# Attention maxima from 64 rows of the array, two pieces side by side, in a transformer tower on one core

## The chip, the cores and the metric

The kernel runs on one core of a Trainium2 chip. The metric is device time of the whole program in microseconds (us), the median of several runs, lower being better.

## The reference, cut to what matters

A batch is 2048 tokens of 64 values; there are eight batches. Around the part that changes, each batch is gathered from a table, normalised, sent through causal attention with one head, normalised again and sent through a routed MLP.

```
h = table[:, 192:256][x]                       # 8 x 2048 x 64, f32
h = h + attention(layernorm(h))
h = h + mlp(layernorm(h))                      # 16 experts, route_id per 64 tokens, 3 ReLU stages

attention:  q = [c_q Wqc, rope(c_q Wqr)],  k = [c_kv Wkc, rope(c_kv Wkr)],  v = c_kv Wv
            wei = softmax(causal(q k^T / 8));  out = wei v
```

The softmax needs a maximum for each query (any number near it does, as long as it is the same for the whole row).

## The kernel before, in words

**Stages.** Five engine programs run side by side, written as one software pipeline. Iteration `b` (from -1 to 8) has 20 steps (`NS`). In iteration `b` the attention of batch `b` runs, the next batch is prepared (normalised, projected, turned) and the MLP of batch `b - 1` runs. Iterations 1 to 6 have all three and are alike.

**Rounded and rest parts.** Queries and keys are split into a rounded high part and the rest (low part). `QKh` is the high part of one block of 512 tokens, with queries in partitions 0 to 63 and keys in 64 to 127. It has two buffers, one for even and one for odd blocks. `QKl` is the low part in the same layout. SyncE copies from them with DMAs into whole-batch tiles: `K1` is [high key; low key], `Q1` is [high query; high query], `K2` and `Q2` hold what is left. A score matmul over `K1` and `Q1` (L692) and one over `K2` and `Q2` (L693) then add up to the full product, already less the row's maximum, which stands in one row of `Q2`.

**Maxima.** They must be known before the scores. The 2048 x 2048 lower triangle is cut into 40 pieces (`NM`) of 128 queries by up to 512 keys. A piece is one float32r matmul on TensorE, `Q1` by `K1` over all 128 rows of the array (L766), into one bank of PSUM. VectorE then takes the maximum of each row of that bank (L989 for a whole bank, L986 for one that the diagonal cuts, which is masked on the way), and sends `m_free`. 

**Banks of the pieces.** A piece goes to bank `M`, or borrows a bank of `S`. `S` has two tiles of two banks each, the scores of step `s` use `S[s % 2]`, and a piece of step `s` may borrow `S[(s + 1) % 2]`. In the steps with two or more pieces the first half of them (rounded up) borrows. A piece in `M` waits until VectorE has read the piece before it in `M`. The scores of step `s + 1` wait in `scores` until VectorE has read the **last borrowed piece** of step `s`.

**The order in a step on TensorE** is written by hand: 4 score matmuls; at point 0 the first half of the step's pieces, with transposes and projections of the next batch (`turn`) behind the first of them, and then an attention or MLP stage (`mlp`); at point 1 the two value matmuls of two steps before (`values`, L711), the other half of the pieces with `turn`, and a stage again. Steps have 1, 2, 3 or no pieces: in iterations 1 to 6 five steps have one (0, 1, 3, 9, 12), seven have two (2, 4, 5, 6, 13, 16, 18), seven have three (7, 8, 11, 14, 15, 17, 19). Iteration 0 has 3 in most of its first ten steps and two in steps 4 and 9; three steps of iteration -1 have four.

**Shapes on the array.** The scores, the old pieces, transposes and MLP use the array 128 rows by 128 columns. The value matmuls have 64 columns each: the two of a step go to the two column halves of the array and write the two halves of bank `Y`. They read float32, which the trace shows as two records a matmul.

Of the kernel before, what the change touches and what calls it, by code (L numbers as in the profile page):

```python
# [14 lines left out]
P = 128  # L15
D = 64
# [115 lines left out]
def tower_kernel(nc, ids, table, consts, rope, small, wi, wo, wr, ws, brt, bst, bi, bo, route, out):  # L132
# [3 lines left out]
    with ExitStack() as ctx:  # L136
# [37 lines left out]
        XT = sb("XT", [P, QB // 2])  # L174
        QK = sb("QK", [P, TPB, P])
        rt = sb("rt", [P, 2, TPB, 2, ROPE])
        QKh = [sb(f"QKh{n}", [P, QB], F32R) for n in range(2)]
        QKl = [sb(f"QKl{n}", [P, QB], F32R) for n in range(2)]
        K1 = [sb(f"K1{n}", [P, SEQ], F32R) for n in range(2)]
        K2 = [sb(f"K2{n}", [P, SEQ], F32R) for n in range(2)]  # L180
# [139 lines left out]
        def borrowed(b, s):  # L320

            todo = pieces(b, s)
            return todo[:(len(todo) + 1) // 2] if len(todo) > 1 else []

        first_banks = [S[1][:, 0:QB], S[1][:, QB:2 * QB], M[:, :], S[0][:, 0:QB], S[0][:, QB:2 * QB]]

# [49 lines left out]
        def _(sp):  # L376
# [15 lines left out]
            def step(b, par, s):  # L392
                attends, before, prepares, _ = on(b)
                if is_it(b, 0) and 5 <= s < 9:
                    e = slice(4 * (s - 5), 4 * (s - 5) + 4)
                    sp.dma_start(experts[:, e, 0:2 * HID], wr[:, e, :]).then_inc(load2, 16)
                if is_it(b, 0) and s == 9:
                    sp.dma_start(experts[:, 0:N_EXPERTS, 2 * HID:EW], brt).then_inc(load2, 16)
                if s == 0 and is_it(b, 1):
                    sp.wait_ge(ready, 4)  # L400
                if s == 13 and prepares:
                    if b < 1:
                        for c in range(BLOCKS):
                            sp.wait_ge(rows_q[b + 1][c], 16 * TPB)
                    else:
                        sp.wait_ge(*rows_in(b + 1))
                    if due(b):
                        sp.wait_ge(h1b_ready, b)
                    sp.dma_start(H1[1 - par][:, :, :], G[1 - par][:, :, :]).then_inc(hres_in, 16)
                for (k, c, nb) in t_events(b, s):  # L410
                    cols, q = slice(QB * c, QB * c + QB), nb % 2
                    if k == "qkT":
                        high, low = QKh[c % 2], QKl[c % 2]
                        sp.wait_ge(qk_high, 4 * nb + c + 1)
                        for dst, src in ((K1[q][0:D, cols], high[D:P, :]), (Q1[q][0:D, cols], high[0:D, :]),
                                         (Q1[q][D:P, cols], high[0:D, :]), (K2[q][0:D, cols], high[D:P, :])):
                            sp.dma_start(dst.bitcast(F32), src.bitcast(F32)).then_inc(dup[c % 2], 16)
                        sp.wait_ge(qk_low, 4 * nb + c + 1)
                        for dst, src in ((K1[q][D:P, cols], low[D:P, :]), (Q2[q][0:D, cols], low[0:D, :])):
                            sp.dma_start(dst.bitcast(F32), src.bitcast(F32)).then_inc(dup[c % 2], 16)  # L420
                    if k == "mT":
                        sp.wait_ge(t_free, t_before("mT", c, nb)[0] + 1)
                        sp.dma_start(Q2[q][D:D + 1, cols].bitcast(F32), mrow[:, :].bitcast(F32)).then_inc(mrow_in, 16)
                for (ev, _, k, c) in f_events(b):
                    if k == "x2T" and s == ev - 2 and before:
                        if is_last(b):
                            if c == 2:
                                sp.wait_ge(hres_in, 16 * BATCH)
                        elif c >= 2:
                            sp.wait_ge(f_free, f_at("mlp1", c - 2, b) + 1)  # L430

                        for r in range(2):
                            e = sp.value_load(route_e[0:1, bass.ds(8 * (b - 1) + 2 * c + r, 1)],
                                              min_val=0, max_val=N_EXPERTS)
                            sp.dma_start(mlp_buffers(c, b)[3][:, r, :], experts[:, bass.ds(e, 1), :].rearrange(
                                "p a n -> p (a n)")).then_inc(w_in[c % 2], 16)
                    if k == "out" and s == ev and before:
                        if is_last(b):
                            sp.wait_ge(o_free, c + 1)
                        else:  # L440
                            sp.wait_ge(f_free, f_at("out", c, b) + 1)
                        sp.dma_start(out_v[bass.ds(b - 1, 1), :, TPB * c:TPB * c + TPB, :].rearrange(
                            "a p t d -> (a p) t d"), O[c % 2][:, :, :]).then_inc(out_dma[c % 2], 16)
# [135 lines left out]
        def _(act):  # L579
# [9 lines left out]
            def step(b, par, s):  # L589
# [12 lines left out]
                for point in range(2):  # L602
                    lb, _, ls = lagging(b, par, s, LAG)
                    if point == 1 and exists(lb) and ls in LAST:

                        act.wait_ge(p_used, NS * lb + ls + 1)
                        nc.scalar.activation(YS[:, :], Y[:, :], ACT.Copy).then_inc(y_free, 1)
                    for (k, c, nb) in t_events(b, s, point):
                        act.wait_ge(t_full, T_INDEX[k, c, nb] + 1)
                        if k == "xT":  # L610
                            ins = nc.scalar.activation(XT[:, :], t_bank(k, c, nb)[:, 0:QB // 2], ACT.Copy)
                        if k == "proj":
                            ins = nc.scalar.activation(QK[:, :, :].rearrange("p t n -> p (t n)"), t_bank(k, c, nb)[:, :], ACT.Copy)  # L613
                        if k == "qkT":
                            if due(96 * (2 * nb + c // 2)):
                                act.wait_ge(dup[c % 2], 96 * (2 * nb + c // 2))
                            ins = nc.scalar.activation(QKh[c % 2][:, :], t_bank(k, c, nb)[:, :], ACT.Copy)  # L617
                        if k == "mT":
                            if due(16 * (4 * nb + c)):
                                act.wait_ge(mrow_in, 16 * (4 * nb + c))  # L620
                            ins = nc.scalar.activation(mrow[:, :], t_bank(k, c, nb)[0:TPB, 0:P], ACT.Copy, scale=-1.0)
                        ins.then_inc(qk_high if k == "qkT" else t_free, 1)
                    for (ev, pt, k, c) in f_events(b):
                        if pt != point or ev != s or not before or k in ("attn", "out"):
                            continue
                        act.wait_ge(f_full, f_at(k, c, b) + 1)
                        bank, x2t, h, w = mlp_buffers(c, b)
                        if k == "x2T":
                            ins = nc.scalar.activation(x2t, bank, ACT.Copy)
                        if k == "in":  # L630
                            ins = relu(h, bank, bi_sb[:, 0:1])
                        if k in ("mlp0", "mlp1"):
                            layer = int(k[3])
                            for r in range(2):
                                cols = slice(ROUTED * r, ROUTED * r + ROUTED)
                                ins = relu(h[:, cols], bank[:, cols],
                                           w[:, r, 2 * HID + layer:2 * HID + layer + 1])
                        ins.then_inc(f_free, 1)
# [26 lines left out]
        def _(pe):  # L665
# [79 lines left out]
                    ins = nc.tensor.transpose(bank[0:TPB, 0:P], nm[c % 2][:, :], ident)  # L745
                ins.then_inc(t_full, 1)

            def piece(n, nb, q, b, s):

                t, g = PIECES[n]  # L750
                c = t // TPB
# [10 lines left out]
                else:  # L762
                    pe.wait_ge(m_free, NM_OPEN)
                w = min(QB, P * (t + 1) - QB * g)
                wide = max(w, 2 * P)
                nc.tensor.matmul(bank[:, 0:wide], Q1[q][:, P * t:P * t + P], K1[q][:, QB * g:QB * g + wide],  # L766
                                 start=True, stop=True).then_inc(m_full, 1)

            def mlp(k, c, b):
# [40 lines left out]
            def step(b, par, s):  # L810
# [9 lines left out]
                for point in range(2):  # L820
# [2 lines left out]
                        if exists(lb):  # L823
                            values(lb, lpar, ls)
                    now = todo[half:] if point else todo[:half]
                    if now:
                        piece(*now.pop(0), b, s)
                    for (k, c, nb) in t_events(b, s, point):
                        turn(k, c, nb, nb % 2)
                    for one in now:  # L830
                        piece(*one, b, s)
                    for (ev, pt, k, c) in f_events(b):
                        if pt == point and ev == s and (attends if k == "attn" and c < NF0 else before):
                            mlp(k, c, b)
# [3 lines left out]
        def _(dve):  # L838
# [156 lines left out]
            def step(b, par, s):  # L995
# [39 lines left out]
                for point in range(2):  # L1035
# [5 lines left out]
                    for (k, c, nb) in t_events(b, s, point):  # L1041
                        if k == "qkT":
                            dve.wait_ge(qk_high, 4 * nb + c + 1)
                            v.tensor_tensor(QKl[c % 2][:, :], t_bank(k, c, nb)[:, :],  # L1044
                                            QKh[c % 2][:, :].bitcast(F32), ALU.subtract).then_inc(qk_low, 1)
                    for (ev, pt, k, c) in f_events(b):
                        if pt != point or ev != s:
                            continue
# [92 lines left out]
```

## Time and profile before

| | |
|---|---|
| median of 3 runs | 666.08 us (665.94 to 667.02) |
| the profiled execution | 667.13 us |
| its span | 665.4 us |
| mean granted TensorE clock | 0.979 of 2.4 GHz |
| busy share PE / DVE / ACT / POOL | 90% / 53% / 50% / 49% |

The page has TensorE as PE and its weight loads as PEld, VectorE as DVE, ScalarE as ACT, GpSimd as POOL, and SyncE's DMA queue as SPq. In a timeline a row is one instruction, or several alike merged (x4), with start and duration in us. The duration of a matmul record includes its way through the array, so rows that follow each other overlap, and the distance from start to start is what a matmul occupies. A bracket gives idle time before a row and what ended it.

### The profile page before, as it was taken

To read this page: it belongs to the slowest core of one execution; us is meant where nothing else is said; L and a number is where in the kernel's file an instruction comes from. 1 tells how busy PE (TensorE), PEld (TensorE's weight loads), DVE (VectorE), ACT (ScalarE), POOL (GpSimd) and SP (SyncE) were. 2 spreads that over 40 slices of the span, in tenths; PEclk is the share of its full clock that TensorE was granted. 3 is DMA by queue.
4 is the path that set the end of the run, shared out by engine and by line. 5 is a ranking of instruction groups with operands and counts; after the bars stand their busy time and mean duration, and the time that the engine had idled before them with its cause. 6 is when DMAs were issued, how large, how long until landed. Compare 5 with 4: busy or idle time off the path is not lost.

```text
span 665.4 us, 9281 instructions
## 1 busy us (share of the span) xinstructions
PE 599.5 (90%) x2926; PEld 380.7 (57%) x2926; DVE 354.6 (53%) x800; ACT 335.3 (50%) x541; POOL 328.3 (49%) x419
## 2 busy tenths in 40 slices
PE   0477889799999999999999999999999999999937
PEld 0354444455666576665666566656665566645526
DVE  4577767664456635664457535663557444651141
ACT  5122344255664565455654566456545565456525
POOL 5775452568526753578346752677255310241120
PEclk9998899799999999999999999999999999999969
DMA  6553555005520345114521453124510542001011
GB/s 84 69 134 77 141 100 133 3 9 137 133 63 15 73 135 121 19 36 114 135 64 10 97 152 78 20 60 96 146 45 1 127 127 56 25 17 49 17 64 32
DMA packets 52722, 50.16 MB, mean 75 GB/s; under 512 B 26115, under 2 KB 37187, under 8 KB 52675
## 3 DMA queue, kind: packets, MB, share of 16 engines
q1 hardware_dynamic: 48578, 45.37, 24.5%
q0 software_dynamic: 4096, 4.20, 7.5%
q8 instruction: 24, 0.39, 0.2%
q14 instruction: 24, 0.19, 0.1%
HBM read 7.47 MB, written 4.19 MB: 18 GB/s over the span
## 4 chain that ended last, share of the span: by engine, by line
PE 83%; DVE 7%; issue 5%; POOL 2%; ACT 1%; DVEq 1%; DMA 1%; POOLq 0%
PE Y L711 19%; PE S L692 10%; PE S L693 9%; PE M L766 8%; PE F L801 8%; PE S L766 5%; PE T L737 4%; PE F L806 4%; PE F L781 4%; PE T L742 2%; PE F L789 2%; POOL G L476 1%; DVE pm L989 1%; PE F L792 1%; DVE M L986 1%
## 5 line engine op out<-in xcount | busy, mean ns | idle before, releaser
L600 ACT ACTIVATE prob<-S 128x1024 f32<-128x1024 f32 (+2 forms) x160 | 143.4, 896 | 144.1 <-PE S L693 142.3
L711 PE MATMUL Y<-prob,X 128*64 128x512 f32 (+3 forms) x640 | 160.9, 559 | 0.0
L692 PE MATMUL S<-Q,K 128*128 128x512 f32 (+1 forms) x320 | 129.4, 408 | 13.0 <-issue 7.8
L476 POOL DMA_INDIRECT G<-in_table,rows_all x128 | 126.4, 988 | 29.3 <-issue 24.7
L693 PE MATMUL S<-Q,K 128*128 128x512 f32 (+1 forms) x320 | 116.7, 369 | 0.0
L989 DVE TENSOR_REDUCE pm<-M 128x1 f32<-128x512 f32 x88 | 60.7, 690 | 65.5 <-PE M L766 65.1
L989 DVE TENSOR_REDUCE pm<-S 128x1 f32<-128x512 f32 x104 | 70.5, 687 | 40.2 <-PE S L766 40.0
L692 PEld LDWEIGHTS S<-Q,K 128*128 128x128 f32 x320 | 60.9, 190 | 35.8 <-issue 22.5
L502 POOL TENSOR_TENSOR stat<-stat,lnc 128x16 f32<-128x16 f32 (+1 forms) x45 | 47.9, 1064 | 62.4 <-DVE stat L969 25.2
L766 PEld LDWEIGHTS M<-K,Q 128*128 128x128 f32 x145 | 27.7, 191 | 85.1 <-issue 41.1
L766 PE MATMUL M<-K,Q 128*128 128x512 f32 (+2 forms) x145 | 68.8, 474 | 0.3 <-DVE pm L989 0.3
L587 ACT ACTIVATE hid<-F,wexp 128x256 f32<-128x256 f32 x112 | 47.0, 471 | 39.6 <-PE F L801 39.4
L693 PEld LDWEIGHTS S<-Q,K 128*128 128x128 f32 x320 | 61.1, 191 | 8.5
L766 PE MATMUL S<-K,Q 128*128 128x512 f32 (+2 forms) x175 | 64.7, 400 | 0.0
L986 DVE CUSTOM_DVE_ANT_0 M<-M,edge_q 128x512 f32<-128x512 f32 (+3 forms) x57 | 33.7, 591 | 48.7 <-PE M L766 48.0
L801 PE MATMUL F<-hid,wexp 128*128 128x256 f32 x224 | 58.9, 385 | 0.2
L517 POOL TENSOR_SCALAR_AFFINE_SELECT prob<-prob 128x256 f32<-128x256 f32 x64 | 26.5, 414 | 63.5 <-ACT prob L600 63.0
L711 PEld LDWEIGHTS Y<-prob,X 128*64 128x64 f32 x640 | 32.1, 136 | 36.6 <-issue 30.4
L550 POOL TENSOR_TENSOR rt<-QK,rope_sb 128x64 f32<-128x64 f32 x56 | 18.4, 351 | 66.4 <-ACT QK L613 66.3
L801 PEld LDWEIGHTS F<-hid,wexp 128*128 128x128 f32 x224 | 39.4, 189 | 9.8 <-ACT hid L587 4.1
L986 DVE CUSTOM_DVE_ANT_0 S<-S,edge_q 128x256 f32<-128x256 f32 (+3 forms) x71 | 29.9, 421 | 25.8 <-PE S L766 25.8
L1044 DVE TENSOR_TENSOR QKl<-T,QKh 128x512 fp32r<-128x512 f32 x31 | 21.4, 692 | 33.2 <-ACT QKh L617 33.2
(146 smaller groups left out, 829.0 us busy)
## 6 DMA issues: line engine op xcount, KB each, us to landing
K<-QKh SPq DMA_DIRECT2D x64, 128.0 KB, 2.3
Q<-QKh SPq DMA_DIRECT2D x64, 128.0 KB, 2.4
wexp<-experts SPq DMA_DIRECT2D x60, 129.0 KB, 2.9
K<-QKl SPq DMA_DIRECT2D x32, 128.0 KB, 2.4
Q<-QKl SPq DMA_DIRECT2D x32, 128.0 KB, 2.6
H<-G SPq DMA_DIRECT2D x8, 512.0 KB, 3.2
out<-O SPq DMA_DIRECT2D x32, 128.0 KB, 2.0
G<-in_table,rows_all POOLq DMA_INDIRECT x128, 3.4
```

The costliest lines, as they stand in the source:

```text
L476: nc.gpsimd.indirect_dma_start(out=G[nb % 2][:, t, :], out_offset=None, in_=table_rows, in_offset=bass.IndirectOffsetOnAxis(ap=rows_all[:, ...
L502: ins = p.tensor_tensor(st[:, row + 1, tiles], st[:, row, tiles], lnc[:, row - 2:row - 1].broadcast_to([P, tiles.stop - tiles.start]), op)
L587: return nc.scalar.activation(dst, src, ACT.Relu, bias=bias)
L600: nc.scalar.activation(prob[s % PBUF][:, first:end], S[s % 2][:, first:end], ACT.Exp).then_inc(p_ready, 1)
L692: nc.tensor.matmul(dst, K1[par][:, ks], Q1[par][:, qs], start=True, stop=False)
L693: ins = nc.tensor.matmul(dst, K2[par][:, ks], Q2[par][:, qs], start=False, stop=True)
L711: ins = nc.tensor.matmul(Y[D * half:D * half + D, q0:q0 + w], X[par][:, part[0], :], prob[s % PBUF][:, col:col + w], start=first and not ( ...
L737: ins = nc.tensor.matmul(bank[:, 2 * P * j:2 * P * j + 2 * P], XT[:, P * j:P * j + P], wqk[:, :, :].rearrange("p a n -> p (a n)"), start=T ...
L766: nc.tensor.matmul(bank[:, 0:wide], Q1[q][:, P * t:P * t + P], K1[q][:, QB * g:QB * g + wide], start=True, stop=True).then_inc(m_full, 1)
L801: ins = nc.tensor.matmul(bank[:, cols], w[:, r, HID * layer:HID * layer + HID], h[:, cols], start=True, stop=True)
L986: nc.vector.tensor_tensor_reduce(bank, bank, edge_q[:, QB - w:QB], 1.0, -KEEP, ALU.add, ALU.max, top).then_inc(m_free, 1)
L989: nc.vector.tensor_reduce(top, bank, AX.X, ALU.max).then_inc(m_free, 1)
```

## The change

A piece becomes the product of high queries and high keys alone, over 64 rows of the array. The pieces of one half step are numbered 0 and 1. Piece 0 reads `Q1` and `K1` in partitions 0 to 63, piece 1 reads `Q1` and `QKh` in partitions 64 to 127. All pieces of a point are issued before `turn`. The first two pieces of a step with two or more now both borrow, so a step with two pieces puts none in `M`. `QKh` is kept for a whole batch, two batches deep. VectorE, which writes `QKl`, takes over a wait that ScalarE had alone.

```diff
-        QKh = [sb(f"QKh{n}", [P, QB], F32R) for n in range(2)]
+        QKh = [sb(f"QKh{n}", [P, SEQ], F32R) for n in range(2)]
...
             todo = pieces(b, s)
-            return todo[:(len(todo) + 1) // 2] if len(todo) > 1 else []
+            return todo[:2] if len(todo) > 1 else []
...
                     if k == "qkT":
-                        high, low = QKh[c % 2], QKl[c % 2]
+                        high, low = QKh[q][:, cols], QKl[c % 2]
...
                         if k == "qkT":
-                            if due(96 * (2 * nb + c // 2)):
+                            if nb > 1:
+                                act.wait_ge(m_free, NM * (nb - 1))
                                 act.wait_ge(dup[c % 2], 96 * (2 * nb + c // 2))
-                            ins = nc.scalar.activation(QKh[c % 2][:, :], t_bank(k, c, nb)[:, :], ACT.Copy)
+                            ins = nc.scalar.activation(QKh[nb % 2][:, QB * c:QB * c + QB], t_bank(k, c, nb)[:, :], ACT.Copy)
...
-            def piece(n, nb, q, b, s):
+            def piece(row, n, nb, q, b, s):
...
-                nc.tensor.matmul(bank[:, 0:wide], Q1[q][:, P * t:P * t + P], K1[q][:, QB * g:QB * g + wide],
+                rows = slice(D * row, D * row + D)
+                keys = (QKh if row else K1)[q][rows, QB * g:QB * g + wide]
+                nc.tensor.matmul(bank[:, 0:wide], Q1[q][rows, P * t:P * t + P], keys,
                                  start=True, stop=True).then_inc(m_full, 1)
...
                     now = todo[half:] if point else todo[:half]
-                    if now:
-                        piece(*now.pop(0), b, s)
+                    for row, one in enumerate(now):
+                        piece(row, *one, b, s)
                     for (k, c, nb) in t_events(b, s, point):
                         turn(k, c, nb, nb % 2)
-                    for one in now:
-                        piece(*one, b, s)
...
                             dve.wait_ge(qk_high, 4 * nb + c + 1)
+                            if due(96 * (2 * nb + c // 2)):
+                                dve.wait_ge(dup[c % 2], 96 * (2 * nb + c // 2))
                             v.tensor_tensor(QKl[c % 2][:, :], t_bank(k, c, nb)[:, :],
-                                            QKh[c % 2][:, :].bitcast(F32), ALU.subtract).then_inc(qk_low, 1)
+                                            QKh[nb % 2][:, QB * c:QB * c + QB].bitcast(F32),
+                                            ALU.subtract).then_inc(qk_low, 1)
```

## Rows read from the trace of the kernel before

**Rows 1.** The page: busy times of the engines, and PE in 40 slices.
```profile
PE 599.5 (90%) x2926; PEld 380.7 (57%) x2926; DVE 354.6 (53%) x800; ACT 335.3 (50%) x541; POOL 328.3 (49%) x419
...
PE   0477889799999999999999999999999999999937
```

**Rows 2.** Windows of 73 us in the middle: busy time and count of each engine.
```profile
160.00:233.00 73.00, 72.01 (x366) 46.20 (x365) 39.67 (x85) 40.88 (x67) 43.15 (x55) 1.00 0.34 80
...
379.00:452.00 73.00, 72.00 (x367) 46.26 (x365) 39.88 (x85) 40.84 (x67) 43.05 (x54) 1.00 0.34 80
```

**Rows 3.** Timeline of PE, 312 to 330 us: start, duration, line, output, shape.
```profile
312.51 0.40 PE L693 MATMUL S<-Q,K 128*128 128x512 f32 x1
312.75 0.39 PE L766 MATMUL M<-K,Q 128*128 128x512 f32 x1
312.98 0.43 PE L792 MATMUL F<-X2T,wi_h 128*128 128x512 f32 x1
313.25 0.40 PE L793 MATMUL F<-X2T,wi_l 128*128 128x512 f32 x1
313.58 1.07 PE L711 MATMUL Y<-prob,X 128*64 128x512 f32 x4
...
326.26 1.03 PE L806 MATMUL F<-wo_sb,hid 128*128 128x96 f32 x8
327.22 1.08 PE L711 MATMUL Y<-prob,X 128*64 128x512 f32 x4
328.23 0.50 PE L766 MATMUL M<-K,Q 128*128 128x512 f32 x1
328.57 0.39 PE L792 MATMUL F<-X2T,wi_h 128*128 128x512 f32 x1
328.80 0.40 PE L793 MATMUL F<-X2T,wi_l 128*128 128x512 f32 x1
```

**Rows 4.** Timeline of PE, 306 to 312 us.
```profile
305.44 0.60 PE L711 MATMUL Y<-prob,X 128*64 128x512 f32 x2
305.96 0.66 PE L742 MATMUL T<-ident_keep,QK 128*128 128x128 f32 x4
306.38 0.48 PE L792 MATMUL F<-X2T,wi_h 128*128 128x512 f32 x1
```

**Rows 5.** Chain of work, 299 to 315 us: start, us, engine and line.
```profile
305.03 1.01 PE Y L711 x4
...
311.12 0.86 PE F L801 x4
```

**Rows 6.** Timeline of all engines, 300 to 306 us.
```profile
300.00 0.50 PE L766 MATMUL M<-K,Q 128*128 128x512 f32 x1
...
300.54 0.69 DVE L989 TENSOR_REDUCE pm<-M 128x1 f32<-128x512 f32 x1 [0.24 <-PE M L766]
...
301.28 0.19 PEld L766 LDWEIGHTS M<-K,Q 128*128 128x128 f32 x1 [0.28 <-DVE pm L989]
301.28 0.50 PE L766 MATMUL M<-K,Q 128*128 128x512 f32 x1
...
301.71 1.08 PE L711 MATMUL Y<-prob,X 128*64 128x512 f32 x4
```

**Rows 7.** Timeline of PE in iteration 0, with idle time in brackets.
```profile
70.63 0.38 PE L766 MATMUL M<-K,Q 128*128 128x256 f32 x1
73.23 0.47 PE L692 MATMUL S<-Q,K 128*128 128x512 f32 x1 [2.21 <-DVE pm L989]
```

**Rows 8.** The costliest groups: the masked reduction in a borrowed bank.
```profile
L986 DVE CUSTOM_DVE_ANT_0 S<-S,edge_q 128x256 f32<-128x256 f32 (+3 forms) x71 | 29.9, 421 | 25.8 <-PE S L766 25.8
```

**Rows 9.** ScalarE's copy into QKh, L617: durations, and what ended idle time before it.
```profile
L617 ACT ACTIVATE QKh<-T x31: 589/598/601, 25.0 to 552.1; 128x512 fp32r<-128x512 f32 x31
L617 ACT ACTIVATE QKh<-F x1: 597/597/597, 31.4 to 31.4; 128x512 fp32r<-128x512 f32 x1
its engine sat idle before it (us, times) until:
  PE T L742: 20.1, 24
  PE F L742: 2.2, 1
```

**Rows 10.** The view of L766, all pieces: idle time of PE's records and of weight loads before them.
```profile
L766 PE MATMUL M<-K,Q x145: 276/497/796, 37.7 to 591.0; 128*128 128x512 f32 x118, 128*128 128x384 f32 x16, 128*128 128x256 f32 x11
its engine sat idle before it (us, times) until:
  issue: 41.1, 54
  DVE pm L989: 29.1, 49
  DVE pm L986: 14.8, 19
```

## The prediction

> **What bounds the kernel now.** I read the page first. PE is busy 90% of the span, and in the slices it is full from the sixth to the third from the end, while the other engines are near half [rows 1]. Windows of one iteration each come next: in 73 us PE is busy for 72.0, five windows in a row alike within 0.1 us, with DVE at 40 and ACT at 41, all at a granted clock of 1.00 [rows 2]. So an iteration is a full queue of matmuls, nothing else comes near, and what the change adds to that queue is added to the time, unless it falls into a wait. The third view is PE's timeline, where the question is how far apart the starts of two matmuls lie, and on what that depends.
>
> Among full-array matmuls the distance is the columns alone: a 512-column piece starts 0.24 us after the L693 before it, and the next matmul 0.23 us after the piece [rows 3]. At the value matmuls it isn't. L793 to L711 is 0.33 instead of 0.23 us: 0.10 more. On the way back the last pass of the value matmuls starts at 305.44 and the next full matmul at 305.96, 0.52 us later [rows 4], where 512 columns of such a pass take 0.43 (a 256-column pass takes 0.86 / 4 = 0.215 in the chain [rows 5]): 0.09 more. And the first full matmul behind the value matmuls holds the next one up: 328.23 to 328.57 is 0.34 instead of 0.23, 0.11 more, since its own weights were not loaded ahead [rows 3]. **Going from one shape of the array to another therefore costs 0.10 us when the new shape comes, and about 0.10 more behind its first matmul: 0.20 together.** The kernel before has two changes of shape a step, 320 in all (160 times `values`, in and out).
>
> **Part 1, changes of shape: +64 us.** I write out the order that the TensorE program gives, before and after, and count where the shape of a matmul differs from that of the one before it. Leaving out iteration -1, where PE mostly waits, the change puts 250 groups of half-row pieces into that order, 33 in each of iterations 1 to 6. Each is entered once. Entries into the column halves stay 160. Entries into the full array go from 160 to 265 (where a half-row group meets the value matmuls, one change serves both), 46 or 48 more changes an iteration in total. Entering half rows: 250 x 0.20 = 50 us. Entering the full array: before, 127 entries begin with a piece or a score (0.20 each) and 33 with a transpose or an f32 stage. Four short transposes behind a change start over 0.42 us [rows 4], hardly more than their 4 x 0.108 of a full stream, so for those 33 I take 0.15, between 0.10 and 0.20. That is 30.4 us. After, 70 begin with a score and 195 otherwise: 43.2 us. The difference is 13. 50 + 13, and 1 for the four groups of iteration -1: 64. Lower bound: 0.10 each for 355 changes, 36 us. Upper bound: 0.21 each, 75 us. No row shows half rows in a stream, so that they pay what column halves pay is the choice here; it is the nearest row.
>
> The Trainium skill says the same in general (TensorEngine Tiling (Array Packing), Key Properties): changing the tiling mode drains the engine, while changing the tile within a mode doesn't. That speaks against this change. The rows of the value matmuls agree, with 0.10 us. If the rule holds for rows as for columns, the sum stands as made; if it doesn't, it is the first rival below.
>
> **Part 2, a new wait: +26 us.** In a step with two pieces the second is issued at point 1. Before, it went to `M`. Now it borrows, and is the last borrowed piece, so the next step's scores wait until DVE has read it. The price is in the trace, where two pieces in `M` follow each other: the piece starts at 300.00, its reduction at 300.54, and takes 0.69; the weights of the next piece load at 301.28 [rows 6]. 1.28 us from start to release. Without the wait the scores would come 0.43 us behind the piece (301.28 to 301.71, the first of its shape with a change behind it [rows 6]), so 0.85 us of PE stands still where nothing lies between. Nothing lies between in steps 2, 4, 5 and 6 of iterations 1 to 7: 28 x 0.85 = 23.8 us. In steps 13, 16 and 18 of iterations 1 to 6 an output stage (0.96 less 0.10 for the change of shape behind it [rows 3]) or an MLP stage (0.86 [rows 5]) covers it. In iteration 0 the MLP stages are missing: steps 4 (a small transpose ahead of the scores, 0.65), 13 (short piece, reduction 0.42 [rows 8], four transposes between: 0.2), 16 (four transposes, 0.4) and 18 (nothing, 0.85) make 2.1. Together 26. That the scores do wait on a reduction is seen once before, 2.21 us in iteration 0 [rows 7]. Queued behind the waiting scores is all of PE; ACT's exponentials come later by as much, and the value matmuls two steps on don't notice, since PE itself is late. Bounds: 0.6 us each (17) if the half-row piece ends sooner, 1.0 each (30).
>
> **Part 3, pairs side by side: -10 us.** Only a point with two pieces makes a pair: 7 in each of iterations 1 to 6, 13 in iteration 0, 2 in iteration 7, 57 in all. The shorter one of each hides: 2560 columns an iteration, 10.2 times 512 in iteration 0 and twice 512 in iteration 7, 42 times 512 in all, at 0.24 us each [rows 3]: 10 us. The row for it is the pair in column halves: two matmuls of 512 columns in 1.01 us, where 256 columns in the full array take 0.86 / 2 = 0.43, so one of 512 would take 0.86 and two 1.72 [rows 5]. Bounds: 0 (they run one after another) and -10. The other 194 single pieces take what they took, since 64 rows stream the same columns.
>
> **Part 4, what costs nothing.** `QKh` for a whole batch: the same copies and DMAs, from other addresses. ScalarE never waited there for a DMA, only for TensorE's transposes [rows 9], so dropping that wait for batches 0 and 1 gives nothing, and VectorE, which takes it over, finds it met; behind its wait stand reductions, but the DMAs of the block two before are many steps old. The new `m_free` wait is for maxima finished before the previous iteration's half. That `turn` stands behind both pieces delays a transpose by one piece, 0.2 us, in a queue that is full anyway. Seven pieces an iteration leave `M`: three follow-ups in `M` wait up to 0.06 us now (301.28 above is one), which gives back 0.3 us an iteration at the very most. In iteration -1 twelve pieces stand before the transposes that they used to enclose: -1 to +2. I put 0 for all of it.
>
> **Sum.** 64 + 26 - 10 = +80, on the profiled execution's 667.1 us: 747. The median before is 1.0 below that execution, so **746 us**.
>
> **Rivals.** *Half rows change shape for free* (rows are only masked, or the small matmuls run in the full array's shape). Then part 1 is 0, the wait of part 2 grows to 1.28 - 0.11 - 0.23 = 0.94 us, 28 x 0.94 + 3 = 29, and pairs give 10 if they overlap: 685, or 695 if not. For it: no row shows half rows; against: the value matmuls differ in columns alone and pay. *The pairs run one after another*: 756. For it: pieces are float32r, the value matmuls float32. *The wait is covered*: 666 + 54 = 720, if DVE reads a half-row piece so early, or the order hides it. *Faster*: half-row pieces overlap with the full matmuls around them, as the two value matmuls do with each other. If every one of 308 pieces took only its issue, 0.02 us, that would be -65 against part 2's 29, hence 630; it decides from 0.09 us saved for each piece (29 / 308). Weight loads before pieces stood idle 44 us for DVE and 41 for nothing visible [rows 10], which looks like room, but the starts of the matmuls lie 0.24 us apart at pieces as elsewhere [rows 3]: that idle time is loads ahead of their turn. 
>
> **How the numbers follow.** The forecast as summed: 0.64. Pairs in series: 0.11. Wait covered: 0.06. Free change of shape: 0.14. Faster by overlap: 0.03, and 0.02 that parts of both make it even. A measurement of this kernel can tell about 0.2% from no change, 1.3 us. The forecast's own range takes part 1 from 48 (0.13 to 0.14 a change) to 75, part 2 from 17 to 30: 721 to 768. To hold 8 in 10 the range reaches down into the free change of shape, to 692, where those cases with pairs in series lie, and up to 772 for a high price together with pairs in series. Slower 0.95, same 0.02, faster 0.03.
>
> **What would show it.** Right: an iteration lasts about 84 us instead of 73; a piece starts 0.33 behind a score and the matmul behind a lone piece 0.43 behind it; the two pieces of a pair start within some hundredths; behind steps 2, 4, 5 and 6 the scores wait for DVE L989 and start 1.28 us behind the piece. Wrong: pieces 0.23 us from both neighbours (free change), pair starts 0.2 us apart (series), no idle time ahead of L692 (covered). A granted clock that falls below 1.00 in the middle, because PE stands still more often, would make the whole forecast too low: it was 1.00 in all five windows [rows 2].

## The result: 738.1 us, 10.7% slower

The changed kernel takes 738.1 us (median, 736.12 to 738.85) where the kernel before takes 666.55 beside it: ratio 1.1065, interval 1.1028 to 1.1102. The forecast was 746, range 692 to 772.

The profiled execution has a span of 737.1 us. Windows of one iteration, now 82.8 us long, are again all alike (busy time and count of PE, PEld, DVE, ACT, POOL, then granted clock, DMA share, GB/s):

```profile
182.00:264.80 82.80, 78.84 (x366) 44.67 (x365) 39.69 (x86) 41.00 (x68) 42.50 (x55) 1.00 0.30 71
...
430.40:513.20 82.80, 78.82 (x367) 44.64 (x365) 39.76 (x86) 41.04 (x68) 42.53 (x55) 1.00 0.30 71
```

Beside [rows 2] the work is the same: 366 matmuls, DVE at 40 us, the clock at 1.00. An iteration is 9.7 us longer (73.1 before, from start to start), where about 11 were forecast. PE's busy time grew by 6.8 us, and 4.0 us of the window is not busy at all, where it was 1.0. Both parts are seen in PE's timeline of the changed kernel, over steps 5 to 9 of an iteration. (Lines have moved a little: L693 and L694 are the scores, L769 the pieces, L712 the value matmuls, L738 the projection, L990 the reduction.)

```profile
323.51 1.07 PE L712 MATMUL Y<-prob,X 128*64 128x512 f32 x4
324.51 0.50 PE L769 MATMUL S<-K,Q 64*128 64x512 f32 x1
325.89 0.47 PE L693 MATMUL S<-Q,K 128*128 128x512 f32 x1 [0.88 <-DVE pm L990]
326.19 0.39 PE L694 MATMUL S<-Q,K 128*128 128x512 f32 x1
326.42 0.39 PE L693 MATMUL S<-Q,K 128*128 128x512 f32 x1
326.65 0.40 PE L694 MATMUL S<-Q,K 128*128 128x512 f32 x1
326.98 0.50 PE L769 MATMUL S<-K,Q 64*128 64x512 f32 x1
326.98 0.50 PE L769 MATMUL S<-QKh,Q 64*128 64x512 f32 x1
327.41 0.44 PE L735 MATMUL T<-ident_keep,X 128*128 128x128 f32 x2
...
333.76 0.50 PE L769 MATMUL M<-K,Q 64*128 64x512 f32 x1
334.19 0.50 PE L693 MATMUL S<-Q,K 128*128 128x512 f32 x1
334.52 0.39 PE L694 MATMUL S<-Q,K 128*128 128x512 f32 x1
334.75 0.39 PE L693 MATMUL S<-Q,K 128*128 128x512 f32 x1
334.97 0.39 PE L694 MATMUL S<-Q,K 128*128 128x512 f32 x1
335.29 0.50 PE L769 MATMUL M<-K,Q 64*128 64x512 f32 x1
335.72 1.08 PE L712 MATMUL Y<-prob,X 128*64 128x512 f32 x4
```

Read the starts. A score to a half-row piece is 0.33 us (326.65 to 326.98), where [rows 3] had 0.24 to a piece over all rows. A lone half-row piece to the next matmul is 0.43 (333.76 to 334.19, 335.29 to 335.72) instead of 0.23, and the score matmul behind it holds the next one 0.33 (334.19 to 334.52). The two pieces of a pair start together, and the next matmul comes 0.43 behind both: the second is free. Before all that, step 6 begins 1.38 us behind the piece of step 5, with PE idle for 0.88. The same place in the timeline of all engines shows the reduction between:

```profile
324.51 0.50 PE L769 MATMUL S<-K,Q 64*128 64x512 f32 x1
325.05 0.69 DVE L990 TENSOR_REDUCE pm<-S 128x1 f32<-128x512 f32 x1 [0.94 <-PE S L769]
...
325.86 0.19 PEld L693 LDWEIGHTS S<-Q,K 128*128 128x128 f32 x1 [1.16 <-issue]
```

It is the pattern of [rows 6], now between a piece and the scores: 0.54 us to the reduction and 0.69 for it, as there. From the reduction's end to the weights of the waiting matmul it is 0.12 us, where [rows 6] has 0.05. In the view of waits the line of it tops the list for the first time (engine line waited for: us in total, times, longest):

```profile
PE S L693 <- DVE pm L990: 28.7, 29, 3.6
```

### The profile page after: what moved, and what is told of

The parts are those of the page before. It is cut to its first block, busy times and chain, and to the rows that moved or that the text cites. A ratio compares the mean times of both kernels' runs of the same rounds, so it can differ in the third digit from the quotient of the medians.

```text
span 737.1 us, 9305 instructions
## 1 busy us (share of the span) xinstructions
PE 651.6 (88%) x2926; PEld 368.1 (50%) x2926; DVE 356.2 (48%) x800; ACT 335.5 (46%) x541; POOL 324.6 (44%) x419
## 4 chain that ended last, share of the span: by engine, by line
PE 82%; DVE 8%; issue 5%; POOL 2%; ACT 2%; DVEq 1%; DMA 1%; POOLq 0%
PE Y L712 18%; PE S L693 11%; PE S L694 9%; PE S L769 9%; PE F L804 7%; PE M L769 5%; PE T L738 5%; PE F L809 4%; PE F L784 4%; DVE pm L990 3%; PE T L743 3%; PE F L792 2%; PE F L795 1%; PE T L735 1%; POOL G L476 1%
## 5 line engine op out<-in xcount | busy, mean ns | idle before, releaser
L693 PE MATMUL S<-Q,K 128*128 128x512 f32 (+1 forms) x320 | 133.5, 421 | 37.7 <-DVE pm L990 28.7
L712 PE MATMUL Y<-prob,X 128*64 128x512 f32 (+3 forms) x640 | 161.4, 561 | 0.0
L990 DVE TENSOR_REDUCE pm<-S 128x1 f32<-128x512 f32 x147 | 99.5, 688 | 108.2 <-PE S L769 107.0
L694 PE MATMUL S<-Q,K 128*128 128x512 f32 (+1 forms) x320 | 117.8, 372 | 0.0
L693 PEld LDWEIGHTS S<-Q,K 128*128 128x128 f32 x320 | 61.4, 192 | 70.3 <-issue 56.6
L769 PE MATMUL S<-K,Q 64*128 64x512 f32 (+2 forms) x164 | 78.2, 478 | 0.0
L769 PEld LDWEIGHTS S<-K,Q 64*128 64x128 f32 x164 | 30.8, 189 | 73.2 <-issue 60.3
L694 PEld LDWEIGHTS S<-Q,K 128*128 128x128 f32 x320 | 61.8, 193 | 7.1
L804 PE MATMUL F<-hid,wexp 128*128 128x256 f32 x224 | 60.8, 394 | 0.2
L987 DVE CUSTOM_DVE_ANT_0 M<-M,edge_q 128x512 f32<-128x512 f32 (+3 forms) x49 | 30.8, 629 | 51.2 <-PE M L769 50.9
L987 DVE CUSTOM_DVE_ANT_0 S<-S,edge_q 128x256 f32<-128x256 f32 (+3 forms) x79 | 32.3, 417 | 39.2 <-PE S L769 39.1
L990 DVE TENSOR_REDUCE pm<-M 128x1 f32<-128x512 f32 x45 | 31.0, 689 | 41.5 <-PE M L769 41.3
L712 PEld LDWEIGHTS Y<-prob,X 128*64 128x64 f32 x640 | 32.2, 136 | 34.6 <-issue 26.9
L769 PE MATMUL M<-K,Q 64*128 64x512 f32 (+2 forms) x93 | 46.0, 494 | 0.2 <-DVE pm L987 0.2
L769 PEld LDWEIGHTS M<-K,Q 64*128 64x128 f32 x93 | 17.4, 187 | 54.0 <-issue 27.0
```

The lines of the kernel that those rows point to most:

```text
L693: nc.tensor.matmul(dst, K1[par][:, ks], Q1[par][:, qs], start=True, stop=False)
L694: ins = nc.tensor.matmul(dst, K2[par][:, ks], Q2[par][:, qs], start=False, stop=True)
L712: ins = nc.tensor.matmul(Y[D * half:D * half + D, q0:q0 + w], X[par][:, part[0], :], prob[s % PBUF][:, col:col + w], start=first and not ( ...
L769: nc.tensor.matmul(bank[:, 0:wide], Q1[q][rows, P * t:P * t + P], keys, start=True, stop=True).then_inc(m_full, 1)
L804: ins = nc.tensor.matmul(bank[:, cols], w[:, r, HID * layer:HID * layer + HID], h[:, cols], start=True, stop=True)
L987: nc.vector.tensor_tensor_reduce(bank, bank, edge_q[:, QB - w:QB], 1.0, -KEEP, ALU.add, ALU.max, top).then_inc(m_free, 1)
```

## The experiments

Ratios are to the kernel before, timed beside each version on the same chip. Where a text gives the length of an iteration, it is the median of six, iterations 1 to 6, in the profiled execution, from one start of the matmul at L704 (which runs once in each; L705 or L702 in other versions) to the next.

**e1: the old rule for borrowing.** Takes the new wait away and leaves the rest.

```diff
-            return todo[:2] if len(todo) > 1 else []
+            return todo[:(len(todo) + 1) // 2] if len(todo) > 1 else []
```

> The changed kernel with the old rule for borrowing (the first half of a step's pieces, rounded up), so that in steps with two pieces the second goes to bank M again. Theory (changes of shape and a new wait add, pairs take off): the wait of 26 us goes, 738 - 26 = 712 us. Rival 1 (the changes of shape cost nothing, the whole loss is the wait): at or below 667. Rival 2 (the wait is covered, the loss is all changes of shape): 738.

Measured 712.6 us, ratio 1.070 (1.066 to 1.075). The wait is worth 738.1 - 712.6 = 25.5 us. PE's wait for DVE before the scores is down to what iteration 0 has anyway:

```profile
PE S L693 <- DVE pm L990: 4.6, 5, 2.0
```

**e2: pieces over all 128 rows, new borrowing.** No half-row shape anywhere.

```diff
-                rows = slice(D * row, D * row + D)
-                keys = (QKh if row else K1)[q][rows, QB * g:QB * g + wide]
+                rows = slice(0, P)
+                keys = K1[q][rows, QB * g:QB * g + wide]
```

> The changed kernel with each piece over all 128 rows again (queries Q1 by K1 with high and low keys), everything else as changed: no half-row shape, no pairs, but the wait of the scores for the second borrowed piece. Theory: 666 + 29 = 695 us (without a change of shape behind the piece the wait is 0.94 us long, 28 times, and 3 for iteration 0). Rival 1: 738. Rival 2: 666.

Measured 694.7 us, ratio 1.044 (1.039 to 1.048). The wait alone already makes the kernel slower. That 694.7 meets the expected 695 is luck: two misses of the same size cancel, as e4 below shows: the base is lower and the wait is dearer than assumed. Its timeline shows the gap with the old shape of piece:

```profile
304.15 0.49 PE L769 MATMUL S<-K,Q 128*128 128x512 f32 x1
305.52 0.47 PE L693 MATMUL S<-Q,K 128*128 128x512 f32 x1 [0.87 <-DVE pm L990]
```

1.37 us again. As release to release is the same with 64 and with 128 rows, the wait isn't a matter of the shape.

**e3: all pieces in the lower row half.** `piece(0, *one, b, s)` in place of `piece(row, *one, b, s)`.

> The changed kernel with all pieces in the lower row half, so that the pieces of a pair can't run side by side; shapes, order and banks as changed. Theory: 57 pairs lose their overlap of 42 times 0.24 us, 738 + 10 = 748 us. Rival (pairs run one after another as it is): 738.

Measured 747.8 us, ratio 1.124 (1.119 to 1.129): 9.7 us over the changed kernel. The two pieces of a point are merged to one row here, 0.23 us from the first to the second (0.73 - 0.50), and the next matmul comes 0.66 behind:

```profile
332.43 0.73 PE L769 MATMUL S<-K,Q 64*128 64x512 f32 x2
333.09 1.13 PE L738 MATMUL T<-wqk,XT 128*128 128x256 f32 x4
```

**e4: all rows and the old borrowing.** Both edits together; left are the batch-wide `QKh`, the moved wait and the new order.

> The changed kernel with pieces over all 128 rows and the old rule for borrowing: what is left of the change is the buffer QKh for a whole batch, the wait moved to VectorE, and all pieces of a point ahead of the transposes. Theory: worth nothing, 666 us, within 2. Rival (the order or the moved wait costs a few us): 670 or more.

Measured 662.05 us, ratio 0.9945 (0.992 to 0.997). It is faster than before, which neither theory had: what I costed at nothing gives 3.7 us. Beside it e2 is 32.6 us slower, where 29 were expected.

**e7: one half, old borrowing.** The edits of e1 and e3 together: against e4 it has the half-row shape and nothing else.

> The changed kernel with the old rule for borrowing and all pieces in the lower row half: beside the run over all rows with the old borrowing (662 us) it holds the changes of shape alone, without pairs and without the wait. Theory: 712.6 + 10 = 722 us; 60 us for 355 changes of shape, 0.17 us each. Rival (pairs save less where no wait follows): 715 or less.

Measured 723.65 us, ratio 1.087 (1.084 to 1.090). 61.6 us over e4, for 363 more changes of shape (355 without iteration -1): 0.17 us each. And 11.0 us over e1, the pairs once more. Neither difference is free of the clock. These are the windows of iteration 0 and of the next, first in e4, then in e7:

```profile
54.80:130.30 75.50, 63.88 (x284) 35.62 (x283) 52.69 (x125) 28.20 (x43) 37.31 (x51) 0.94 0.38 86
130.30:203.10 72.80, 72.14 (x368) 46.30 (x368) 39.18 (x85) 40.98 (x68) 42.99 (x55) 1.00 0.33 80
```

```profile
57.00:146.50 89.50, 80.58 (x284) 40.46 (x283) 52.96 (x125) 28.37 (x42) 36.28 (x50) 0.81 0.32 71
146.50:226.50 80.00, 79.71 (x366) 45.40 (x365) 39.28 (x85) 41.30 (x67) 40.89 (x53) 1.00 0.31 73
```

At a granted clock of 1.00 an iteration is 80.1 us long in e7 and 72.7 in e4: 7.3 us for 48 more changes of shape, 0.15 each. In iteration 0 e7 has 45 more changes and is 14.0 us longer, at a mean granted clock of 0.81 against 0.94 (stretches at 1.2 GHz among those at 2.4). At 0.15 us a change the 363 make an estimated 56 us; the other 6 or so come with the lower clock. Why it was lower in e7 no run shows.

**e5 and e6: one group a step.** All pieces of a step at point 0, where two of them make a pair; e5 in row halves, e6 over all rows.

```diff
-                half = (len(todo) + 1) // 2
+                half = len(todo)
...
-                        piece(row, *one, b, s)
+                        piece(row % 2, *one, b, s)
```

(The first edit in TensorE's and VectorE's program; e6 has that of e2 too.)

> The changed kernel with all pieces of a step at point 0 (in TensorE's and VectorE's program), two and two in the row halves. By the written order 573 changes of shape instead of 683, 108 pairs instead of 57 (79 instead of 42 times 512 columns hidden), and the second borrowed piece is read early, so the wait of the scores goes. Theory, with the price of a change as runs so far show it (about 0.17 us): 738 - 19 - 25 - 9 = 685 us. Rival (cost goes with the number of half-row pieces, not with their groups): 738 - 25 - 9 = 704.

> The kernel of the one group, with pieces over all 128 rows: the same order and banks without half-row shapes. Theory: as the changed kernel with all rows and the old borrowing, 662 us or 1 to 3 less, since behind the value matmuls no lone piece waits for its weights; so the half rows still cost 20 to 25 us even when grouped. Rival (grouping brings its own wait for bank M or the reductions): above 666.

Measured: e5 679.2 us (ratio 1.019, 1.017 to 1.021), e6 655.7 us (0.984, 0.982 to 0.987). Both are below what was expected, e5 by 6 us and e6 by 3 to 6: one group a step gives something that no term had. The distance between the two is as expected, the same kernel with full-array pieces is 23.5 us faster. The count makes it 253 x 0.17 = 43 for changes of shape, less 79 x 0.24 = 19 for pairs: 24 (20 at 0.15 us a change). The page of e6:

```profile
span 652.8 us, 9305 instructions
## 1 busy us (share of the span) xinstructions
PE 590.3 (90%) x2926; PEld 378.6 (58%) x2926; DVE 341.6 (52%) x800; ACT 334.3 (51%) x541; POOL 329.4 (50%) x419
```

**e8 and e9: one pair in each step.** An attempt to give half rows their best case, and its twin over all rows.

```diff
-MT_AT = (12.5, 16, NS + 2, NS + 9.5)
+MT_AT = (12.5, 16, NS + 2, NS + 10)
-MAX_AT = {11: 3, 12: 1,
...
+MAX_AT = {s: 2 for s in range(10, NS + 10)}
...
                     if point == 1:
+                        for row, one in enumerate(todo if b >= 0 else []):
+                            piece(row % 2, *one, b, s)
                         lb, lpar, ls = lagging(b, par, s, LAG)
```

(With the old rule for borrowing. VectorE's reductions move to point 1 as well, and iteration -1 keeps its order.)

> A version meant to give half rows their best case: in iterations 0 and on, two pieces a step in steps 10 to 29 of a batch (20 pairs of 20), right ahead of the value matmuls, so that a pair adds one change of shape and not two or three; first piece in a borrowed bank, second in M; the last transposed maximum a step later. 472 changes of shape, 150 pairs (118 times 512 columns hidden). Theory: from 662 us (all rows) + 152 x 0.2 - 118 x 0.24 - 3 = 661 us, level with the same order over all rows within 3. Rival (row halves pay less than they save once each group is a pair): 645 to 655. Rival (the scores wait for the borrowed piece again, 0.2 us or more a step): 680.

> The same order, banks and steps as the pair-a-step version, pieces over all 128 rows. Theory: 320 changes of shape, no pairs, 658 to 662 us, so that the half rows in pairs bring nothing over it. Rival (the order is what costs or gives): then it moves with the pair-a-step version to 650 or 680.

Measured: e8 705.0 us (1.057, 1.055 to 1.059), e9 703.5 us (1.056, 1.054 to 1.058). Neither came where I put it, and the rival with a wait of the scores, 680, is 25 us short too. That wait is there, since with the pieces right ahead of the value matmuls the reduction of the borrowed piece comes late, but it isn't all. PE's waits in e9 between 150 and 620 us (L690 is the scores, L743 the transposed maxima, L735 the projection):

```profile
PE S L690 <- DVE pm L989: 11.4, 24, 0.6
PE T L743 <- ACT XT L608: 6.4, 6, 1.1
PE T L735 <- issue: 6.3, 12, 0.5
PE S L690 <- issue: 5.2, 6, 0.9
```

An iteration of e9 is 78.0 us long, with PE idle for 5.2 of them. The scores' wait for the reduction is at most 2.8 of these (11.4 and 5.2 us over six iterations); the rest is waits ahead of the transposed maxima and the projection, which no text forecast. By the count e8 should be some 2 us faster than e9 (152 changes at 0.17 are 26 us, 118 times 0.24 are 28), and it is 1.5 slower. Waits of this size can swallow work on either side, so the pair shows only that halves in pairs gave nothing here.

**e10 and e11: the kernel before with the order alone.** e10 has this edit and no other. e11 adds `half = len(todo)` in both programs and the new borrowing.

```diff
-                    if now:
-                        piece(*now.pop(0), b, s)
+                    for one in now:
+                        piece(*one, b, s)
                     for (k, c, nb) in t_events(b, s, point):
                         turn(k, c, nb, nb % 2)
-                    for one in now:
-                        piece(*one, b, s)
```

> The kernel before with one edit: both pieces of a point go ahead of the transposes and projections, instead of one ahead and one behind. Theory: this is where the 3 to 4 us of the run with all rows and the old borrowing come from, since a projection that waits for ScalarE's copy then has a second piece in front of it: 662 to 663 us. Rival (they come from QKh kept for a batch and the moved wait): 666.

> The kernel before with all pieces of a step at point 0 ahead of the transposes and the first two borrowing, nothing else: QKh, its waits and the shape of the pieces as before. Theory: as the one-group kernel with all rows, 655.7 us within 1.5, 1.6% under the kernel before; the buffer and the moved wait have no part in it. Rival (the moved wait or the buffer gives a part): 658 or more.

Measured: e10 663.5 us (0.9971, 0.9960 to 0.9981), e11 654.1 us (0.984, 0.982 to 0.985). The order alone gives 1.8 us where e4 had 3.7; the intervals of e4 and e10 just meet. In the traces an iteration lasts 73.1 us before, 72.8 in e10 and 72.7 in e4, so over the alike iterations the order gives practically all of what e4 gained. The other 2 us lie in iteration 0 (77.4 us before, 76.9 in e10, 75.5 in e4). Whether the batch-wide `QKh` or the moved wait gives them, or executions differ there, stays open. e11 shows that the gain of e6 needs nothing of the buffer. **e11 and e6 are the fastest versions of this study and can't be told apart, 1.6% under the kernel before.**

## Why the prediction was right, and where not

The direction, the mechanisms of parts 1 to 3 and the size came as forecast; the sum was 8 us too high, and one step, part 4, failed. The 8 us are mostly in the alike iterations, which are 9.7 us longer where the forecast had about 11.

*Part 1, changes of shape, +64 us.* Right in place, too dear by more than it seems. e7 against e4 gives 61.6 us, but that closeness is partly luck: some 6 us of it come with the lower clock of e7's iteration 0, which no term had. At a clock of 1.00 a change costs 0.15 us, where the sum had 64 / 363 = 0.18, so the term should have been about 56. Which of its prices is too high isn't shown. The choice that row halves pay what column halves pay holds to 0.01 us in the timeline (0.33 and 0.43). The Trainium skill's rule (TensorEngine Tiling (Array Packing), Key Properties) is that a change of mode drains and a change of tile doesn't. This trace agrees with both halves of it: 0.33 us from a score to a piece, nothing between the pieces of a pair. The rival of a free change would have left e1 at 667; it is at 712.6.

*Part 2, the new wait, +26 us.* 25.5 us by e1. In kernels over all rows it costs more, 694.7 - 662.05 = 32.6 us, where 29 were expected for e2: there no change of shape hides in it. Per wait, 1.33 to 1.38 us from piece to scores were seen where 1.28 was read from bank M. The row for 1.28 was no clean release: the piece at 301.28 starts 0.24 us behind the matmul ahead of it, at 301.04, as it would have without any wait.

```profile
301.04 0.39 PE L693 MATMUL S<-Q,K 128*128 128x512 f32 x1
```

*Part 3, pairs, -10 us.* 9.7 us by e3, 11.0 by e7 less e1. The rival of pairs in series fell: e3 is what series looks like. In an alike iteration, though, the pairs give only 0.9 us (83.7 in e3 less 82.8, and 80.1 in e7 less 79.2 in e1) where five times 0.24 were forecast, so the six alike iterations hold 5 us where 7 were forecast. That the whole kernel comes to 10 again is in part luck. The concurrency that the Trainium skill describes for row groups (TensorE: Matmul & The Clock Gate, Part 3) is in this trace, with both starts at 326.98.

*Part 4, put at 0.* This step failed. It gave 3.7 us (e4), of which the order gives 1.8 (e10) and the rest isn't placed. I had reasoned that a transpose delayed by a piece costs nothing in a full queue, and not asked for the other side. A projection has to wait, and it waits less when the second piece runs ahead of it. PE's idle time before the projection between 140 and 560 us, before and in e10:

```profile
PE T L737 <- issue: 4.2, 12, 0.4
```

```profile
PE T L737 <- issue: 1.7, 6, 0.3
```

What it waits for is not what I wrote in the text ahead of e10, ScalarE's copy of the projection's input. That copy ended 2.8 us earlier. In the kernel before:

```profile
304.92 0.38 ACT L611 ACTIVATE XT<-T 128x256 f32<-128x256 f32 x1
307.29 0.69 DVE L1044 TENSOR_TENSOR QKl<-T,QKh 128x512 fp32r<-128x512 f32 x1 [3.04 <-ACT QKh L617]
308.08 1.10 PE L737 MATMUL T<-wqk,XT 128*128 128x256 f32 x4 [0.41 <-issue]
308.83 0.47 PE L766 MATMUL S<-K,Q 128*128 128x256 f32 x1
```

VectorE's subtraction, which reads bank `T`, ends at 307.98, and the projection starts 0.10 us behind it, as at every such wait of the alike iterations. It needs the bank. The second piece, at 308.83 here, has 256 columns; with it ahead the idle time falls to 0.29 us. At the other such wait of an iteration the second piece has 512 columns, and 0.29 us becomes 0.07 to 0.09. Together that is the 0.3 us by which an iteration of e10 is shorter.

The parts as measured, -3.7 + 61.6 - 11.0 + 25.5 = +72.4 against +71.6, add up by construction, since they are the steps from the kernel before over e4, e7 and e1 to the changed one. They don't confirm one another. The independent readings are e3 for the pairs (9.7 against 11.0) and e2 for the wait (32.6 without changes of shape).

What stays open: why one group a step brings e11 another 9 us over e10. An iteration is 72.1 us long in e11 and 72.8 in e10, 4 us over the six alike ones; the rest lies mostly in iteration 0, 73.6 against 76.9 us. PE is idle for about as long in an alike iteration of both (0.8 and 0.7 us), so there the gain is in how close the matmuls stand. A lone piece behind the value matmuls loads its weights in the open, which e11 avoids; that would fit, but no run has it alone.

## What to carry to other kernels

Row halves of the array cost by the group, not by the piece. Here a group costs one or two changes of shape (355 for 250 groups) of about 0.15 us each, and a matmul of 512 columns hidden beside another gives back at most 0.24. No version with half rows beat its twin over all rows: it was 50.6 us slower with scattered groups (e1 against e4), 23.5 with one group a step (e5 against e6), and level within 1.5 with every group a pair (e8 against e9). When an edit changes which buffer a result goes to, look up who waits for that buffer: a rule for two banks, one line long, cost 25 us, more than twice what the pairs brought. And run the leftovers of a change without its main idea. The best versions here keep the old matmul and take from the change that pieces run ahead of the transposes, with all pieces of a step in one place, which wasn't in the change. Last, where a price is read as a difference of two runs, compare the granted clock of both, stage by stage.

## What was not expected of the hardware

A matmul over 64 rows took as long as one over 128, and its release wasn't sooner either, which the lower bound of part 2 had left room for: the reduction began 0.54 us behind the piece in both shapes (324.51 to 325.05 above, and [rows 6]). And a busier TensorE had the lower clock: in iteration 0 PE is busy for 80.6 us of 89.5 in e7, at a granted clock of 0.81, and for 63.9 of 75.5 in e4, at 0.94. The same work is busy for longer at a lower clock, so these shares don't say why it fell.
